# Axial attention on one core: projections, shift and output projection at other places of the loop

**Trace summary.** One profiled execution on the slowest core, in us unless ns is written; L12 is line 12 of the kernel. 1 busy time (PEld: TensorE's weight loads), 2 busy tenths in 40 slices (PEclk: granted clock), 3 DMA queues, 4 the chain that ended last, 5 costly groups with the idle time before them and its releaser, 6 DMA issues.

```text
span 335.2 us, 9852 instructions
## 1 busy us (share of the span) xinstructions
PE 300.2 (90%) x3754; PEld 215.8 (64%) x3754; DVE 247.9 (74%) x490; ACT 201.5 (60%) x324; POOL 200.5 (60%) x191
## 2 busy tenths in 40 slices
PE   2777888999999999999999999999999999999775
PEld 1555665676767676766666676767676767666544
DVE  1497977777787786868686877777878867656864
ACT  0102567776767676767776867767676767675430
POOL 7004589956849493949495867768494829266000
PEclk9997999999999999999999999999999999999998
DMA  6940093847382839384755647392929293757411
GB/s 175 299 113 0 3 231 75 198 100 170 72 186 67 185 79 202 79 174 108 152 130 125 157 104 178 77 205 51 200 54 204 57 203 81 170 116 192 94 33 31
DMA packets 36422, 42.99 MB, mean 128 GB/s; under 512 B 5392, under 2 KB 22416, under 8 KB 36400
## 3 DMA queue, kind: packets, MB, share of 16 engines
q1 hardware_dynamic: 34272, 40.00, 52.8%
q0 software_dynamic: 720, 1.97, 2.4%
q10 hardware_dynamic: 1408, 0.72, 0.8%
HBM read 4.92 MB, written 4.19 MB: 27 GB/s over the span
## 4 chain that ended last, share of the span: by engine, by line
PE 64%; ACT 16%; issue 7%; DVE 6%; DMA 3%; POOL 1%; SPq 1%; ACTq 1%; DVEq 0%
PE work_b L848 11%; PE work_b L958 10%; PE sum_ps L933 9%; PE attn_ps L948 9%; PE work_a L848 8%; ACT probs L491 7%; PE score_ps L921 6%; ACT gate_t L473 4%; DMA x_sb<-in_x 3%; PE score_ps L913 3%; ACT qk L460 3%; PE score_ps L896 2%; PE work_a L835 2%; DVE ch_stats L623 2%; PE work_a L903 1%
## 5 line engine op out<-in xcount | busy, mean ns | idle before, releaser
L678 DVE TENSOR_REDUCE row_max<-score_ps 128x8 bf16<-128x1024 f32 x64 | 76.5, 1218 | 52.1 <-PE score_ps L896 52.1
L491 ACT ACTIVATE probs<-score_ps,exp_scale 128x1024 f32<-128x1024 f32 x64 | 70.0, 1122 | 9.3 <-PE score_ps L921 9.3
L384 POOL TENSOR_TENSOR qk_part<-qk,qk_part 128x512 f16<-128x512 f32 x60 | 69.0, 1181 | 4.1 <-ACT qk_part L466 4.1
L375 POOL TENSOR_TENSOR xt_lo<-xt,xt_cut 128x512 fp32r<-128x512 f32 x14 | 18.0, 1285 | 62.5 <-DVE xt_cut L565 62.5
L958 PE MATMUL work_b<-wo_sb,og 128*128 128x128 f32 x248 | 35.3, 285 | 4.8 <-ACT gate_t L473 3.8
L933 PE MATMUL sum_ps<-probs,twos 128*32 128x512 f32 x256 | 34.9, 618 | 1.8 <-ACT probs L491 1.8
L948 PEld LDWEIGHTS attn_ps<-probs,v_sb 128*32 128x32 f32 x1024 | 28.6, 112 | 11.9 <-issue 10.8
L958 PEld LDWEIGHTS work_b<-wo_sb,og 128*128 128x128 f32 x248 | 30.0, 191 | 9.6 <-issue 7.1
L948 PE MATMUL attn_ps<-probs,v_sb 128*32 128x128 f32 x1024 | 35.1, 279 | 0.0
L466 ACT CAST qk_part<-qk 128x512 f16<-128x512 f32 x60 | 35.0, 646 | 0.0
L921 PE MATMUL score_ps<-stack 128*128 128x128 f16 x512 | 34.1, 220 | 0.0
(11 more groups left out here) (146 smaller groups left out, 628.8 us busy)
## 6 DMA issues: line engine op xcount, KB each, us to landing
stack<-qk_part SPq DMA_DIRECT2D x241, 128.0 KB, 2.4
out<-y_sb SPq DMA_DIRECT2D x32, 128.0 KB, 1.9
x_sb<-in_x SPq DMA_DIRECT2D x7, 512.0 KB, 9.2
stack<-qk_part POOLq DMA_DIRECT2D x15, 128.0 KB, 4.1
x_sb<-in_x SPq DMA_DIRECT2D x2, 256.0 KB, 5.8
w_sb<-in_L_conv_Wkv ACTq DMA_DIRECT2D x1, 256.0 KB, 7.8
w_sb<-in_L_conv_Wq ACTq DMA_DIRECT2D x1, 128.0 KB, 6.7
w_sb<-in_L_conv_Wg ACTq DMA_DIRECT2D x1, 128.0 KB, 7.5
```

The source lines that it names most:

```text
L384: nc.gpsimd.tensor_tensor(qk_part[:, b, 2 * j + 1, g], qk[:, g, j], qk_part[:, b, 2 * j, g], ALU.subtract).then_inc(qk_lo, 1)
L491: nc.scalar.activation(probs[:, pb, HALVES[half]], score_ps[:, HALVES[half]], ACT.Exp, scale=exp_scale[:, 1:2]).then_inc(probs_sb, 1)
L678: nc.vector.reduce_max(row_max[:, quads, 0:PAIR * HG], score_ps[:, quads], AX.X).then_inc(max_sb, 1)
```

**Old kernel.**

| | before |
|---|---|
| median of 3 runs | 336.08 us (335.51 to 336.81) |
| the profiled execution's own time | 336.91 us |
| its span | 335.2 us |
| PE (TensorE matmul) busy | 300.2 us, 90% |
| DVE (VectorE) busy | 247.9 us, 74% |
| ACT (ScalarE) busy | 201.5 us, 60% |
| POOL (GpSimd) busy | 200.5 us, 60% |
| chain that ended last: PE / ACT / issue / DVE | 64% / 16% / 7% / 6% |

**Computes.**

```python
xg = group_norm(x)                       # 32 groups, over the whole image
xn = layer_norm(xg) * ln_g + ln_b        # over the 128 channels
q, k, v = xn @ Wq, xn @ Wkv              # 128 -> 256 each
attn = softmax(q k^T * 32 ** -0.5)       # per row and head, 128 x 128
out = (attn v) * sigmoid(xn @ Wg + bg)
x = x + out @ Wo + bo
```

**Modification.** Everything here is a new order of the same products, with other banks and a shorter variance.

- TensorE: ahead of the shift of the first pair there is no longer a v projection; the turned maxima are followed by `attend`. The second half of v is projected behind `scores(it, b, 0)`, followed by both gate projections. Behind `scores(it, b, 1)` stand three of the four q and k projections instead of two; the first one stands ahead of the turned maxima.
- The turned maxima go to the first bank of `score_ps` instead of `work_a`, and the output projection to `attn_ps` instead of `work_b`.
- ScalarE copies the second half of v and the second q and k bank behind both exponentials, and makes three of the four upper casts of q and k at the start of the next step; GpSimd's lower parts and the stacking transfers follow them. SyncE alone issues the transfers of the last step.
- VectorE's mean and variance come from `bn_aggr`, and its gating is cut into pieces that stand between other work.

```diff
+        out_bank = attn_ps[:, 0]
+        turned_max = score_ps[:, 0, 0]
...
                 sp.wait_ge(qk_hi, 4 * it + 4)
-                sp.wait_ge(qk_lo, 4 * it)
                 if not is_int(it) or it >= 2:
                     sp.wait_ge(score_done[1], 2 * it - 2)
                 for slot, r in SP_SLOTS if is_shared(it) else ALL_SLOTS:
+                    if (slot, r) == (1, 0):
+                        sp.wait_ge(qk_lo, 4 * it)
                     copy_stack(sp, b, slot, r, stacked[b])
 
             def store(pair, buf):
...
                     store(2 * it - 2, 0)
+                    if has_next(it):
+                        copy_stacks(it + 1, 1 - b)
                     store(2 * it - 1, 1)
-                if has_second(it):
-                    copy_stacks(it + 2, b)
...
+            def lower_part(it, b, g, j):
+                pool.wait_ge(qk_hi, 4 * it + 2 * g + j + 1)
+                nc.gpsimd.tensor_tensor(qk_part[:, b, 2 * j + 1, g], qk[:, g, j], qk_part[:, b, 2 * j, g],
+                                        ALU.subtract).then_inc(qk_lo, 1)
...
+                late = has_prev(it) and has_next(it)
+                if late:
+                    lower_part(it + 1, 1 - b, 0, 1)
+                residual(it)
+                if late:
+                    lower_part(it + 1, 1 - b, 1, 0)
+                if has_second(it):
+                    xt_lower(it + 2, b)
+                if late:
+                    lower_part(it + 1, 1 - b, 1, 1)
+                if has_third(it):
+                    layer_norm(it + 3, 1 - b)
+                if has_prev(it) and has_fourth(it):
                     group_norm(it + 4, b)
                 if has_second(it):
-                    xt_lower(it + 2, b)
-                if has_third(it):
-                    layer_norm(it + 3, 1 - b)
...
+            def take_v(it, b, half):
+                act.wait_ge(v_ps, 2 * it + half + 1)
+                rows = slice(half * PAIR, (half + 1) * PAIR)
+                nc.scalar.copy(v_sb[:, b, rows, :],
+                               (work_b, work_a)[half][:].rearrange("p (s n) -> p s n", s=PAIR)).then_inc(v_rdy, 1)
 
             def take_max(pair):
                 act.wait_ge(max_ps, pair + 1)
-                nc.scalar.copy(neg_max[:], work_a[:, 0:P]).then_inc(negmax_sb, 1)
+                nc.scalar.copy(neg_max[:], turned_max[:]).then_inc(negmax_sb, 1)
 
...
+                nxt, second = has_next(it), has_second(it)
+                late = has_prev(it) and nxt
+
+                if late:
+                    upper_part(it + 1, 1 - b, 0, 1)
+                if second:
+                    take_xt(it + 2)
                 take_max(2 * it)
-                if has_next(it):
-                    take_v(it + 1, 1 - b)
+                if nxt:
+                    take_v(it + 1, 1 - b, 0)
+                if late:
+                    upper_part(it + 1, 1 - b, 1, 0)
+                if late:
+                    upper_part(it + 1, 1 - b, 1, 1)
                 for half in range(2):
                     softmax_exp(2 * it, 0, half)
-                if has_next(it):
-                    for g in range(HG):
-                        take_gates(it + 1, 1 - b, g)
-                if has_second(it):
-                    take_xt(it + 2)
+                if nxt:
+                    take_v(it + 1, 1 - b, 1)
+                    take_gates(it + 1, 1 - b, 0)
+                if second:
+                    xt_upper(it + 2, b)
+                if nxt:
+                    take_gates(it + 1, 1 - b, 1)
+
+                if second:
+                    take_qk(it + 2, 0, 0)
                 take_max(2 * it + 1)
-                if has_second(it):
-                    xt_upper(it + 2, b)
-                    take_qk(it + 2, 0, 0)
+                if second:
+                    upper_part(it + 2, b, 0, 0)
+                for half in range(2):
+                    softmax_exp(2 * it + 1, 1, half)
+                if second:
                     take_qk(it + 2, 0, 1)
-                    upper_parts(it + 2, b, 0)
-                softmax_exp(2 * it + 1, 1, 0)
-                if has_second(it):
-                    take_qk(it + 2, 1, 0)
-                softmax_exp(2 * it + 1, 1, 1)
-                if has_second(it):
-                    take_qk(it + 2, 1, 1)
-                    upper_parts(it + 2, b, 1)
+                    for j in range(2):
+                        take_qk(it + 2, 1, j)
 
...
+                for s in range(ROWS):
+                    done = nc.vector.bn_aggr(ln_mv[:, b, s], ln_stats[:, b, s])
+                done.then_inc(ln_bn, 1)
+
+            def ln_variance(it, b):
+                dve.wait_ge(ln_bn, 2 * it + 2)
+                nc.vector.tensor_scalar(ln_mv[:, b, :, 1], ln_mv[:, b, :, 1], EPS, None, ALU.add).then_inc(
+                    ln_mv_ready, 1)
 
...
             def step(it, b):
+                prev = has_prev(it)
+
                 find_max(2 * it, 0)
-                if has_prev(it) and has_third(it):
-                    ln_stats_of(it + 3, 1 - b)
+                if prev:
+                    add_residual(it - 1, 0, 0)
                 find_max(2 * it, 1)
-                if not has_prev(it):
-                    ln_stats_of(it + 3, 1 - b)
-                    first_group_norm(it + 4)
-                if not has_next(it):
-                    return last_step(it, b)
-                if has_prev(it):
-                    add_residual(it - 1, 0, 0)
-                    gate(it - 1, 1 - b, 1, 1)
-                for n in range(2):
-                    find_max(2 * it + 1, n)
+                if prev:
+                    invert(2 * it - 1)
                 if has_second(it):
                     cut_xt(it + 2)
-                if has_prev(it):
-                    add_residual(it - 1, 1, 1)
+                if has_third(it):
+                    ln_stats_of(it + 3, 1 - b)
+                    dve.wait_ge(ln_bn, 2 * it + 7)
+                if prev:
+                    gate_attention(it - 1, 1 - b, 1)
                 if has_third(it):
                     ln_combine(it + 3, 1 - b)
+                if prev:
+                    inverses_to_psum(2 * it - 1)
+                if has_third(it):
+                    ln_variance(it + 3, 1 - b)
+                if prev:
+                    divide_by_sums(2 * it - 1, 1)
+                if not prev:
+                    first_group_norm(it + 4)
+
+                find_max(2 * it + 1, 0)
+                if prev:
+                    add_residual(it - 1, 1, 1)
+                find_max(2 * it + 1, 1)
+                invert(2 * it)
                 gate(it, b, 0, 0)
 
-            def last_step(it, b):
-
-                gate(it - 1, 1 - b, 1, 1)
-                add_residual(it - 1, 0, 0)
-                for n in range(2):
-                    find_max(2 * it + 1, n)
-                gate(it, b, 0, 0)
-                add_residual(it - 1, 1, 1)
-                gate(it, b, 1, 1)
-                add_residual(it, 0, 0)
-                add_residual(it, 1, 1, work_a)
-
             steps_of(dve, step)
+            add_residual(STEPS - 1, 0, 0, work_b)
+            invert(2 * STEPS - 1)
+            gate(STEPS - 1, (STEPS - 1) % 2, 1, 1)
+            add_residual(STEPS - 1, 1, 1, work_a)
 
...
-            def transpose_max(pair, free_sem, free_at):
+            def transpose_max(pair):
                 pe.wait_ge(max_sb, 2 * pair + 2)
-                pe.wait_ge(free_sem, free_at)
-                nc.tensor.matmul(work_a[:, 0:P], row_max[:].rearrange("p r k -> p (r k)"), minus_ident[:],
+                nc.tensor.matmul(turned_max[:], row_max[:].rearrange("p r k -> p (r k)"), minus_ident[:],
                                  start=True, stop=True).then_inc(max_ps, 1)
...
+            def attend(it, b, half, pb, last=False):
 
                 pair = 2 * it + half
                 pe.wait_ge(v_rdy, pair + 1)
+                if not last and (not is_int(pair) or pair >= 1):
+                    pe.wait_ge(y_rdy, pair)
...
+            def project_qk_part(it, b, g, j):
+                pe.wait_ge(xt_hi_rdy, it + 1)
+                upper_heads(j, g, b, first_qk_banks[j])
+                pe.wait_ge(xt_lo_rdy, it - 1)
+                lower_heads(j, g, b, first_qk_banks[j]).then_inc(qk_ps, 1)
...
                 scores_by_query(it, b, 0, 0)
-                if not nxt:
-                    return last_step(it, b)
                 if prev:
-                    project_out(2 * it - 2, 0, qk_sb, 4 * it + 3)
+                    project_out(2 * it - 2, 0)
                 scores_by_query(it, b, 0, 1)
-                if not prev:
-                    project_qk(1, 1, 1)
                 if prev:
                     sum_probs(it - 1, 1, 1)
+                else:
+                    project_qk(1, 1, 1)
+                if second:
+                    pe.wait_ge(qk_sb, 4 * it + 4)
+                    transpose_x(it + 2, b)
+                if nxt:
```

(184 more changed lines are left out.)

2 lines of the change are left out of this document (removed).

**Estimate beforehand.** TensorE was taken to bound the loop; 2.0 us of added waits minus about 0.7 gave 1.3 us a step, 18 us over 14 steps, less a microsecond for the last: 353 us, between 343 and 362.

**After the run.** The edit cost 4.7% of the run time.

The changed kernel takes 351.87 us (median of 4 runs, 350.71 to 352.58) against 335.79 us for the kernel before (4 runs, 335.36 to 336.81). The ratio is 1.0471, with a 95% interval of 1.0432 to 1.0509: 16.1 us, or 4.7%, slower. The spans of the profiled executions are 349.9 and 335.2 us.

The account below looks back on a forecast made before the run.

Parts of the forecast that it names:

- What bounds the loop: Whole step: TensorE is busy 17.23 of 17.85 us, so a new order can gain at most about 0.6 us.
- The added wait: Third projection behind the scores: due at 2.46 us, work_a free at about 3.5; 1.0 us idle TensorE twice a step.
- What it is set against: TensorE's old waits for a bank and for the exponentials are swallowed: about 0.7 us a step off the added 2.0.
- The microsecond taken off for the last step: End of the loop: a microsecond less than the 18 us from 14 steps of the changed form.
- The shift: Shift of the scores: its latency, formerly covered by a projection, is covered by the attention products; no separate size given.
- Off the path: bn_aggr, the gating pieces and the stacking transfers were expected to keep some slack; no size given.
- The other side: Projections fill the exponentials, old waits vanish, the copy comes in time: 17.2 us a step, 329 us; chance of faster 0.06.

**Why the prediction was right.**

**The main cause.** The changed kernel is 4.7% slower because the change puts two ScalarE copies behind both exponentials of their pair, and these copies free the PSUM bank `work_a` for the third of three projections that follow the stacked scores in a row. TensorE, which bounds the loop, stands idle 0.8 us for each of them, twice a step. With both copies moved between the two exponentials and nothing else touched, the kernel took 328.73 us against 351.87: 23.1 us over 29 waits, 0.80 us each. With either alone it took 339.94 and 340.87 us. The whole loss of 16.1 us is these 23.1 us less about 7 us that the new order gives back.

**What bounds the loop.** The prediction said that TensorE does, and that a new order of the same products could gain no more than its idle 0.6 us a step. That held: TensorE's busy time is 300.1 us against 300.2, and the two fastest kernels here, both with the two copies early, need 17.20 and 17.29 us a step where the kernel before needs 17.85.

**The added wait.** The prediction put it at 1.0 us: third projection due 2.46 us after the scores start, bank free at 3.5. The wait was right, but both of its ends were put late. In the changed kernel products in a row start 0.23 us apart (167.42, 167.65, 167.87), so with a free bank the third projection would start at about 168.10, 2.35 us after the scores (an estimate). It starts at 3.31. The exponentials end 2.78 us after the scores start, as in the kernel before, but the copy starts 0.1 us before the recorded end of the second one, and TensorE follows the end of the copy by 0.05 us, where the prediction allowed 0.14 for the handoff. The wait is then 3.31 - 2.35 = 0.96 us, and two of them 1.92 where 2.0 was said. (The profile shows 0.80 us of idle time for the same wait, as it counts from the modelled end of the product before.) That the third projection starts at 2.49 with both copies moved, close to the 2.46, is chance: there too it follows its copy by 0.06 us. So the moved copies give back 0.82 us each and leave 0.14.

**What it is set against.** The prediction took off 0.7 us for waits of the kernel before that vanish. One is that of the output projection for a gate's bank, 3.0 us in 11 steps; the other is that of the scores for the exponentials, from the same list of TensorE's waits, 100 to 295 us:

```profile
PE score_ps L896 <- ACT probs L491: 2.4, 11, 0.3
```

Neither is in the changed kernel's list for 100 to 300 us. What vanished is worth 1.92 - 1.08 = 0.84 us a step by the step times, of which 17.85 - 17.29 = 0.56 shows with both copies moved, where twice 0.14 is still waited. The term was a little small and the added waits a little large, and the two errors add up: 1.08 us a step, where 1.3 was said. Over 14 steps this gives 15 us, where 18 were said. The microsecond taken off for the last step cannot be told from noise: the medians differ by 1.0 us more than the 15.1 of the steps, the spans by 0.4 us less. 353 us was forecast and 351.87 measured.

**The shift.** The shift takes the row maxima off the scores, and TensorE needs ScalarE's copy of them. The prediction said that the attention products cover this latency, which a projection covered before. They do: with both copies moved that copy ends at 163.93 us, and the shift starts at 164.15, behind the attention products. With the projections put back in front of the shift, and their copies early, the kernel took 328.09 us, against 328.73 with them behind the scores: no difference beyond the intervals.

**Off the path.** bn_aggr, the pieces of the gating and the stacking transfers were said to keep some slack. All of them, and the late casts, are in the kernel with the two copies moved, which has TensorE busy through 17.29 of 17.29 us. The sixteen transfers of a step are issued there from 156.70 to 167.36 us and land 2.4 us after issue, so they are there by about 169.8, and the scores that read them start at 173.33.

**The other side.** The prediction named 329 us, at 17.2 us a step, as the time if the copy came in time. The kernel in which it does, but for 0.14 us, took 328.73, at 17.29 us a step. That the figures meet so closely is in part luck: 0.65 us off each of 14 steps would have given 327. With TensorE's order of the changed kernel, where two copies stand makes the difference between 329 and 352 us. The reverse test says the same: with a projection back in front of each shift but the copies still late, the kernel took 379.64 us, the slowest of all, for then the occupied bank is wanted one projection earlier and each wait grows to 1.5 us in the profile.

TensorE has to wait for these copies in any case, as the third projection overwrites values that ScalarE has not yet read. The Trainium skill adds in "PSUM — Partial Sum Buffer", section "PSUM bank collisions raise a hardware error", that two engines must not touch the same bank and quadrant at once, and that the semaphore therefore has to guard the bank and not the address. No run here shows it, as each kernel keeps that wait.

**What to carry to other kernels.**

When products move on TensorE, list for each the bank that it writes and the copy that frees this bank, and then look what stands ahead of that copy on the engine that makes it. Here two short copies a step (0.6 us each), each behind two exponentials (2.1 us together), cost TensorE 23.1 us, three times what the fastest kernel here gained on the kernel before (7.7 us). Between the two exponentials such a copy cost almost nothing, because only the first half of the scores was wanted early; the kernel before had a q and k copy there. Test such a claim by moving the copy alone: a kernel in which the order of the matmuls is kept separates the wait from the order at once.

**What the runs showed that was not expected.**

- The chain that ended last can name an engine that is off the path. In the changed kernel it gave GpSimd 31% and "issue" 31%; with one line moved on ScalarE (v's copy alone) it gave TensorE 70% and GpSimd 6%, although GpSimd's list was the same. The list of TensorE's waits named the cause in both: two waits for `work_a` a step, then one.
- ScalarE's next instruction was recorded as starting up to 0.1 us before the recorded end of the exponentials (168.42 against 166.41 + 2.12 = 168.53), so adding recorded durations made this chain of ScalarE instructions a little too long.
- After a wait a projection takes 0.34 us from its first product to its second, and 0.23 us where it follows straight on another projection. That is not the price of the wait as such: with both copies moved, the first projection behind the stacked scores takes 0.32 us (165.36 to 165.68) with no wait in front of it. What broke here with the wait was the row of like products, and per wait it cost about 0.1 us beyond the wait's length.
- A bank can be waited for without a line in the list of waits. With both copies moved, the third projection still starts 0.14 us later than the spacing of the products before it gives. Comparing starts shows it; the idle times do not.
